# The turn of the f32 contexts: copy moved from VectorE to ScalarE, three transposes one step earlier, halves added by VectorE

**Profile.** One profiled execution on the slowest core, in us unless ns is written; L12 is line 12 of the kernel. 1 busy time (PEld: TensorE's weight loads), 2 busy tenths in 40 slices (PEclk: granted clock), 3 DMA queues, 4 the chain that ended last, 5 costly groups with the idle time before them and its releaser, 6 DMA issues.

```text
span 1371.8 us, 32051 instructions
## 1 busy us (share of the span) xinstructions
PE 1288.4 (94%) x10401; PEld 848.5 (62%) x10401; DVE 1094.9 (80%) x2928; ACT 1014.6 (74%) x2146; POOL 932.9 (68%) x1682
## 2 busy tenths in 40 slices
PE   5899999999999999999999999999999999999945
PEld 3555555667666666666666666666666666666534
DVE  4366766888888888888888888888888888888677
ACT  3478777887778777887778777887878877777521
POOL 4076767767777777767777777767777777777800
PEclk8689999999999999999999999999999999999976
DMA  3210111102110111102111011101110021100000
GB/s 91 69 39 21 37 40 43 33 6 62 51 37 21 45 43 37 31 25 63 45 33 31 21 52 47 37 25 48 49 37 22 5 62 51 37 10 10 23 4 16
DMA packets 58541, 50.06 MB, mean 36 GB/s; under 512 B 15509, under 2 KB 42966, under 8 KB 58376
## 3 DMA queue, kind: packets, MB, share of 16 engines
q1 hardware_dynamic: 58376, 48.03, 12.5%
HBM read 10.04 MB, written 4.19 MB: 10 GB/s over the span
## 4 chain that ended last, share of the span: by engine, by line
PE 71%; DVE 13%; ACT 6%; issue 6%; SPq 1%; DMA 1%; POOL 0%; POOLq 0%; ACTq 0%; DVEq 0%
PE scores_ps L1442 15%; PE rowmax_ps L1425 14%; PE values_ps L1470 11%; PE values_ps L1456 4%; PE values_ps L1458 4%; DVE pair_max L983 3%; ACT above L684 3%; PE miscA L1513 3%; PE values_ps L1476 2%; PE miscA L1499 2%; PE miscB L1502 2%; PE miscB L1489 2%; ACT prob L740 2%; DVE wide_q L371 1%; PE miscB L1507 1%
## 5 line engine op out<-in xcount | busy, mean ns | idle before, releaser
L626 POOL TENSOR_TENSOR prob_lo<-prob 128x256 f16<-128x256 f32 x1024 | 615.9, 622 | 349.6 <-ACT above L684 343.7
L740 ACT ACTIVATE prob<-scores_ps 128x512 f32<-128x512 f32 x1024 | 611.5, 600 | 206.0 <-PE scores_ps L1442 204.8
L983 DVE CUSTOM_DVE_ANT_0 pair_max<-rowmax_ps,above 128x512 f32<-128x512 f32 x512 | 353.2, 690 | 193.6 <-ACT above L684 175.5
L1442 PE MATMUL scores_ps<-cq,kk 100*128 100x512 f32 x1024 | 390.4, 456 | 17.2 <-ACT prob L740 11.2
L684 ACT ACTIVATE above<-rowmax_ps 128x512 f32<-128x512 f32 x512 | 303.9, 594 | 21.7 <-PE rowmax_ps L1425 20.2
L628 POOL TENSOR_TENSOR prob_lo<-prob 128x128 f16<-128x128 f32 x512 | 254.3, 497 | 4.5 <-ACT prob L740 4.5
L1442 PEld LDWEIGHTS scores_ps<-cq,kk 100*128 100x128 f32 x1024 | 177.0, 191 | 88.5 <-issue 33.5
L1470 PE MATMUL values_ps<-prob,c_full 128*64 128x384 f32 x1024 | 222.0, 512 | 0.0
L1425 PE MATMUL rowmax_ps<-kk,cq 98*128 98x512 f32 x512 | 208.5, 407 | 10.9 <-DVE row_max L983 10.5
L1425 PE MATMUL rowmax_ps<-kk_diff,cq 98*128 98x512 f32 x512 | 206.5, 403 | 0.6 <-ACT above L684 0.5
L1456 PEld LDWEIGHTS values_ps<-cval,prob 128*128 128x128 bf16 x2560 | 174.0, 101 | 30.0 <-issue 20.3
(11 more groups left out here) (258 smaller groups left out, 1743.9 us busy)
## 6 DMA issues: line engine op xcount, KB each, us to landing
kk<-stage_hi SPq DMA_DIRECT2D x125, 66.0 KB
kk<-stage_hi SPq DMA_DIRECT2D x125, 64.0 KB
kk<-stage_lo SPq DMA_DIRECT2D x125, 64.0 KB
kk_diff<-stage_hi SPq DMA_DIRECT2D x64, 66.0 KB
x_in<-in_L_attn_h_t_dram SPq DMA_DIRECT2D x8, 512.0 KB, 4.3
out_dram<-y SPq DMA_DIRECT2D x64, 64.0 KB
x_res<-in_L_attn_h_t_dram SPq DMA_DIRECT2D x56, 64.0 KB, 1.9
cq<-cq SPq DMA_DIRECT2D x8, 392.0 KB
```

Source lines behind the costliest of these rows:

```text
L626: pool.tensor_tensor(prob_lo[:, r, part], prob[:, r, part], prob_hi[:, r, part], ALU.subtract)
L740: nc.scalar.activation(prob[:, u % 2 * NRING + tile % NRING, :], scores_ps[u % 2][:, :], ACT.Exp).then_inc(prob_ready, 1)
L983: nc.vector.tensor_tensor_reduce(out=pair_max[:, :], in0=rowmax_ps[1][:, :], in1=above[:, j % 2, :], scale=1.0, scalar=LOWEST, op0=ALU.add ...
L1442: mm(to[:, :], kk[h][:, t * P:(t + 1) * P], cq[par][h % 2][:, cols(half)], start=True, stop=True)\
```

**Timings so far.**

| | before |
|---|---|
| median of 3 runs | 1375.57 us (1375.21 to 1376.94) |
| the profiled execution's own time | 1373.74 us |
| its span | 1371.8 us |
| TensorE matmul busy | 1288.4 us (94%) |
| VectorE busy | 1094.9 us (80%) |
| ScalarE busy | 1014.6 us (74%) |
| GpSimd busy | 932.9 us (68%) |
| chain of waits, by engine | PE 71%, DVE 13%, ACT 6%, issue 6% |
| the relu of 512 columns on ScalarE (L684) | 594 ns each |
| the maximum on VectorE (L983) | 690 ns each |

**Computes.**

```python
scores = jnp.einsum('bhsd,bhtd->bhst', q, k) * scale
attn = jax.nn.softmax(scores, axis=-1)
o = jnp.einsum('bhst,bhtd->bhsd', attn, v_c)
```

**Modification.** ScalarE makes the copy to `ctx_t`, behind the exponentials and the relu of u = 6 (step 3). The turn runs at the end of step 3 instead of the end of step 4, as three transposes against the identity instead of three matmuls against `both_halves` (33 columns, which added the two halves as they turned). VectorE adds the halves from PSUM at the place of the normalisation, behind the maximum of step 4, and the reciprocal and the product read the sum from SBUF.

```diff
-        both_halves = sb("both_halves", [P, W])
+        whole_sum = sb("whole_sum", [P, NT - NSPLIT, W])
...
+            def move_context(n):
+                act.wait_ge(whole_used, NT * (n + 1))
+                nc.scalar.copy(ctx_t[:, :], values_ps[1][:, 0:HALF - SPLIT]).then_inc(ctx_moved, 1)
...
+                        if u == 6 and n > 0:
+                            move_context(n - 1)
...
-            def move_context(n):
-
-                dve.wait_ge(whole_used, NT * (n + 1))
-                nc.vector.tensor_copy(ctx_t[:, :], values_ps[1][:, 0:HALF - SPLIT]).then_inc(ctx_moved, 1)
-
             def normalize_whole(n, h, par):
...
-                acc = values_ps[1][:, 0:rest * FW].rearrange("p (s c) -> p s c", c=FW)
-                chain_h.link(nc.vector.reciprocal(row_sum_inv[:, 1, 0:rest], acc[:, :, DC]))
-                nc.vector.tensor_tensor(context[par][:, NSPLIT:NT, h * DC:(h + 1) * DC], acc[:, :, 0:DC],
+                halves = values_ps[1][:, 0:rest * P].rearrange("p (s k c) -> p s c k", s=rest, k=2)
+                chain_h.link(nc.vector.tensor_reduce(whole_sum[:, :, :], halves[:, :, 0:W, :], AX.X, ALU.add))
+                chain_h.link(nc.vector.reciprocal(row_sum_inv[:, 1, 0:rest], whole_sum[:, :, DC]))
+                nc.vector.tensor_tensor(context[par][:, NSPLIT:NT, h * DC:(h + 1) * DC], whole_sum[:, :, 0:DC],
                                         row_sum_inv[:, 1, 0:rest].unsqueeze(2).to_broadcast([P, rest, DC]),
                                         ALU.mult).then_inc(values_used[1], 1)
...
-                    if before:
-                        move_context(n - 1)
...
-                    last = mm(values_ps[1][:, k * FW:k * FW + W], ctx_t[:, k * P:(k + 1) * P], both_halves[:, :], start=True, stop=True)
+                    last = tr(values_ps[1][:, k * P:(k + 1) * P], ctx_t[:, k * P:(k + 1) * P], ident[:, :])
...
-                        if d == 4 and behind:
+                        if d == 3 and behind:
                             turn_values(n - 1)
```

More of the change, by code:

```diff
@@ L293, in mla_fp4_ffn_kernel @@
         values_used = [sem(f"values_used{i}") for i in range(2)]
-        chain_h = Chain(sem("chain_h"), 2)
+        chain_h = Chain(sem("chain_h"), 3)
         ctx_transposed, ctx_t_ready = sem("ctx_transposed"), sem("ctx_t_ready")
@@ L308, in mla_fp4_ffn_kernel @@
         N_DOWN_W, N_UP_W, N_FFN_W = 10, 10, 5
-        N_CONSTS = 19
+        N_CONSTS = 16
         W_TURNED = 3 * DC + 2
@@ L849, in _ @@
             copy_xq_t(LAST - 1, miscB)
+            move_context(B * H - 1)
             def copy_context_pair(m):
@@ L1208, in batch @@
                         chain_s.mark(wquant.store())
[L1210 to L1214, removed]
             row_statistics(0, 0)
@@ L1274, in _ @@
             store_quantized(LAST - 1, quantize_both)
-            move_context(B * H - 1)
             normalize_whole(B * H - 1, H - 1, 1)
```

**Forecast.** TensorE was taken to set the pace. Transposes (0.33 us) and a 0.04 us later start made about 0.37 us a head, cut by VectorE's lost copy to about 0.2 us, 13 us over 63 heads: 1388 us, range 1358 to 1403.

**Effect.** Change in run time: +1.8%.

The changed kernel takes 1403.68 us (median of 4 runs, 1400.38 to 1406.25) against 1376.26 us for the kernel before on the same chip (4 runs, 1375.21 to 1377.67). The ratio is 1.0178, with a 95% interval of 1.0151 to 1.0205: slower by 27 us. The profiled execution took 1406.25 us.

The account below looks back on a forecast made before the run.

Parts of the forecast that it names:

- the saving of the shorter turn becomes a wait: TensorE before step 5's f32 products: 0.59 us of work goes, but products can't start before about 635.65 against 635.61.
- The signal from the product to TensorE: Between the context being ready at 635.54 and TensorE's products of step 5: about 0.1 us.
- the transposes push the stretch back by 0.33 us in step 3: Three f32 transposes on TensorE in step 3 delay the normalisation chain and the step 5 products by 0.33 us a head.
- the copy which VectorE loses gives back time early in a head: Where VectorE is late early in a head, the lost copy returns up to 0.55 us; taken for a quarter of heads.
- this credit: The up to 0.55 us from VectorE's lost copy in a quarter of heads, leaving about 0.2 us lost a head.
- the prediction's own sum: Gate to step 5 products: 0.33 us of transposes plus 0.04 us later start, about 0.37 us a head.
- The product at the end of the chain: VectorE's last normalisation link before the step 5 products, taken at 0.26 us, ending at 635.14 before the sum is added.
- the 0.47 us that the chain had to spare: In the kernel before, the last normalisation link ends at 635.14 and TensorE starts step 5's products at 635.61.
- the copy is hidden on ScalarE: ScalarE's 384-column copy, about 0.46 us, is hidden: ScalarE busy 74%, gate and up products before the turn in step 3.
- The way to the other side: Step 4's maximum comes early without VectorE's copy, nothing waits, 16 us appear: 1359 us; chance of over 0.2% faster 0.30.

**Why the prediction was right in direction and too small.**

**The cause of the loss.** The change puts two things on the path between the gate product of step 3 and the f32 products of step 5: the three transposes ahead of the scores of step 4, and VectorE's sum behind the maximum of step 4. This stretch grew from 4.47 to 4.89 us in a pass, while each other stretch stayed within 0.04 us. Built up part by part, it reads: 4.47 us before; transposes alone, in the old place and without a sum, 4.33 us; the sum added, 4.63 us; the turn moved ahead of the scores of step 4, 4.91 us; the copy moved to ScalarE, 4.89 us. So the sum, with its link and the slower product that comes with it, costs 0.30 us, the early place 0.28 us, the shorter turn gives 0.14 us, and who copies makes no difference there. With 63 passes, the 0.42 us that remain are the 27 us that the kernel lost.

**That the saving of the shorter turn becomes a wait: right.** The prediction said that the f32 products of step 5 can't start before the normalisation that follows the maximum of step 4, whatever TensorE saves ahead of them. The changed kernel waits there (TensorE's matmuls 15.3 us and its weight loads 40.7 us over the execution), and with the sum left out it took 1.0024 times the time before instead of 1.0178. The sum was put at 0.36 us and took 0.36 us. The signal from the product to TensorE was put at about 0.1 us and took 0.06 us.

**That the transposes push the stretch back by 0.33 us in step 3: right in kind.** With the turn put back at the end of step 4, and the copy on VectorE, the kernel fell from 1.0131 to 1.0053 times the time before. The relu of step 4 ended 3.03 us behind the gate product with the turn early and 2.70 us with it late. The reason is the order on ScalarE and VectorE: exponentials, relu and maximum of step 4 all start from the scores and probes of step 4, and only work of TensorE behind those scores runs beside them. In the old place the transposes made no head slower than the kernel before; ahead of the scores they hold up both queues. In one head of eight, the first of a sequence, the place made no difference: there VectorE comes to the maximum late by work of its own, and the whole 0.35 us is the sum.

**That the copy which VectorE loses gives back time early in a head: wrong, and this is the step that failed.** The prediction took 0.55 us for a quarter of the passes as given back and so went from 0.37 us in a pass down to about 0.2 us, or 13 us. No stretch of the pass became shorter on average by more than 0.04 us. VectorE stands idle for 0.48 us before the maximum of step 4, for ScalarE's relu, with the copy gone, and for as long with the copy alone put back on VectorE; there 48 passes took 20.11 us each against 20.10 us. Where VectorE was late, in the first head of a sequence, the maximum started 3.42 us behind the gate product, against 3.43 us before, so there too nothing came back. Instead of 0.2 us a pass lost 0.42 us. Without this credit the prediction's own sum, 0.37 us times 63, is 23 us, or about 1399 us, inside its range; the measured 1403.68 us lies just above the range.

**The product at the end of the chain was mis-sized.** It was taken at 0.26 us, as it reads from PSUM in the kernel before. It took 0.43 us, because it now reads both operands from SBUF while GpSimd works there: in the last pass, with nothing on GpSimd beside it, it took 0.26 us, and with the sum kept in PSUM 0.26 us in every pass. The Trainium skill, "SBUF — State Buffer", section "Who interferes with whom", says that a VectorE instruction with two SBUF inputs contends with a GpSimd instruction that reads SBUF, and that one with at most one does not, outside the modes that use two ports. The trace agrees, with 0.43 us beside 0.26 us. What this term was worth in the whole is less clear: with the sum in PSUM the kernel took 1.0143 times the time before (1.0115 to 1.0171), an interval that overlaps the 1.0151 to 1.0205 of the changed kernel, and a pass was 0.05 us shorter, not 0.17 us. With the product at its measured length and no credit, the prediction's sum would be 0.33 us of transposes, 0.40 us of sum and link, 0.17 us of product and 0.06 us of signal, less the 0.47 us that the chain had to spare: 0.49 us. Five heads of eight lost 0.47 to 0.50 us; the other three lost 0.35 or 0.36 us, as their stretch was longer already, for work of ScalarE or VectorE. So that the forecast without its credit, 1399 us, comes near is in part luck: its product is 0.17 us too short, and three heads lost less than it would give with the right product.

**That the copy is hidden on ScalarE: right for this kernel, and not in general.** The copy took 0.48 us on ScalarE, against the 0.46 us forecast. With the turn in step 3 it made no difference to a pass. With the turn in step 4 the copy on ScalarE made the kernel 1.0101 instead of 1.0053 times the time before, as ScalarE then runs without a gap from the relu of step 3 to that of step 4. A busy share of 74% did not show this.

**The way to the other side** was that the maximum of step 4 would come earlier once VectorE had lost its copy, and 16 us appear. It could not: that maximum waits for ScalarE. And even with the sum left out the kernel took 1.0024 times the time before; only with the transposes back in step 4 and the copy back on VectorE as well did it get faster, 0.993, or about 10 us and not 16, since three heads of eight are held in that stretch by ScalarE (two) or VectorE (one).

**What to carry to other kernels.**

When a step shrinks on the busiest engine, look for the wait that ends next after it, and add up the chain that feeds that wait with the new durations: here it had 0.47 us of slack, and the change put 0.57 us into it (0.40 us of sum and link, 0.17 us of a slower product) and 0.33 us of transposes ahead of it. Moving work of the busiest engine earlier is only free if nothing that other engines wait for stands behind it: work belongs behind the products that feed the others, not ahead of them. Relief for an engine counts only where that engine is what others wait for; ask what ended its idle time before crediting it.

**What the runs showed of the hardware.**

Two VectorE products of the same 96 elements differed by 0.18 us by the memory of one operand alone: 435 ns with both in SBUF while GpSimd subtracts in SBUF, 257 ns with one in PSUM or with GpSimd idle. The long ones end with GpSimd: in the changed kernel 57 of the 64 products took 376 to 439 ns, and each of them ended 0.11 to 0.12 us behind the end of the GpSimd instruction that ran beside it. The other seven took 0.26 us; in five of these GpSimd's instruction ended within 0.10 us of the product's start. With the copy back on VectorE the last product met a long addition on GpSimd and took 1.00 us, again until 0.11 us behind its end.

The normalisation of 128 columns two instructions later does the same. It took 0.34 us where it did not meet GpSimd so, as in 52 of 56 cases of the kernel before, and 0.60 us (median, changed kernel) or 0.77 us (sum in PSUM, where it starts earlier) where it did, in 42 of 56 cases each; each of these ended 0.08 to 0.09 us behind a GpSimd instruction. So a wait for GpSimd that one instruction is rid of can pass to the next one that works in SBUF.

A copy of 384 f32 columns from PSUM took 479 ns on ScalarE (median) and 547 ns on VectorE (mean).

TensorE's granted clock in the setup differs between executions. From 44 to 56 us it was 0.85 of full speed in the profiled execution of before (window, busy us of PE, PEld, DVE, ACT, POOL, granted clock, DMA share, GB/s):

```profile
44.00:56.00 12.00, 10.57 (x46) 6.29 (x45) 6.45 (x19) 5.72 (x14) 0.00 (x0) 0.85 0.11 31
```

and 0.64 in that of the changed kernel:

```profile
44.00:56.00 12.00, 11.11 (x43) 8.63 (x42) 2.69 (x9) 3.55 (x10) 0.00 (x0) 0.64 0.06 17
```

Over the kernels, VectorE's first product of turned contexts started at 95.4 to 101.8 us, with the clock in this window between 0.50 (the lower of the two levels, 1.2 GHz, throughout) and 0.85. In the changed kernel and in the one before TensorE had been busy for all of the 8 us ahead of the window, at a granted clock of 0.50 and 0.62, so a lack of work just ahead of it did not set them apart; what does was not found. That product started at 95.6 us before and at 100.6 us in the changed kernel, but also at 95.8 and 101.7 us in two kernels with the changed kernel's setup (turn back in step 4; sum in PSUM). So these 5 us of 32.6 us of difference between the two spans are not put down to the change, and single executions are read here by the length of a pass.
